# A third buffer for the query and key stacks, nine-column value tiles and attention without its loop

### What does this kernel compute?

```python
xn = layernorm(x)
Q, K, V = xn @ W_q + b_q, xn @ W_k + b_k, xn @ W_v + b_v      # 16 heads of 8
scores = (Qh @ Kh.T + Qh . rel_k[clip(k - q, -2, 2) + 2]) / sqrt(8)
attn = softmax(where(causal, scores, -1e9))
s = (attn @ Vh + attn . rel_v[clip(k - q, -2, 2) + 2]) @ W_o + b_o
probs = softmax(xn @ gate_w + gate_b)                          # 8 experts
mask = the two best experts of each token
g = silu(sum over those experts of relu(xn @ w1 + b1) @ w2 + b2)
out = x + s * g
```

### Which lines change?

It has four parts. The stacks get three buffers; batch n uses buffer n modulo 3, and the constant rows of the third are loaded in the first stage too (three more constant loads). On the queue of SyncE both halves of the stacks of b+2 are read right behind the second half of the maxima of b, before the stage loads, and wait only for the exponentials' matmuls of b-1. The value tile holds 9 columns a head in place of 32: a matmul still takes 32 columns as weights, and these now run into the values of the next heads, where zeros were; the rows of the result that come of them are not used. The loop over batches 4 to 27 is written out, so that all counts and addresses are constants.

```diff
-        q_st = [sb_up_to_1(f"q_st{i}", [P, H, S], BF16) for i in range(2)]
-        k_st = [sb_up_to_1(f"k_st{i}", [P, H, S], BF16) for i in range(2)]
+        q_st = [sb_up_to_1(f"q_st{i}", [P, H, S], BF16) for i in range(NST)]
+        k_st = [sb_up_to_1(f"k_st{i}", [P, H, S], BF16) for i in range(NST)]
...
-                    for i in range(2):
+                    for i in range(NST):
                         cst(q_st[i][0:PROD, :, :], c["c_stair_q"][:, None, :].to_broadcast([PROD, H, S]))
...
-    v_aug = [sb(f"v_aug{i}", [P, TT, H, 32]) for i in range(4)]
+    v_aug = [sb(f"v_aug{i}", [P, TT, H * VW + 32 - VW]) for i in range(4)]
...
-        for b in range(-3, 4):
-            one(b, b // 2, b % 4, b)
-        with eng.Fori(1, NB // 4 - 1) as j:
-            for u in range(4):
-                one(j * 4 + u, j * 2 + u // 2, u, None)
-        for b in range(NB - 4, NB + 2):
-            one(b, b // 2, b % 4, b)
+        for b in range(-3, NB + 2):
+            one(b, b // 2, b % 4)
...
                 if on[0]:
                     rows_of_max(0, 1)
+                if on[2]:
+                    n, v, hn, _ = at(2)
+                    if on[-1]:
+                        sp.wait_ge(exp_ps, b * NS)
+                    for half in range(2):
+                        sp.wait_ge(parts_out[v][half], hn * 16 + 16)
+                        stack(n, half)
+                if on[0]:
                     if on[-1]:
                         sp.wait_ge(scattered, b * 64)
                     load_stage(b)
-                if on[2]:
-                    n, v, hn, _ = at(2)
-                    if on[0]:
-                        sp.wait_ge(exp_ps, b * NS + 3)
-                    sp.wait_ge(parts_out[v][0], hn * 16 + 16)
-                    stack(0, v)
                 if on[1]:
                     rows_of_max(1, 0)
...
-                if on[2]:
-                    n, v, hn, _ = at(2)
-                    if on[0]:
-                        sp.wait_ge(exp_ps, b * NS + 6)
-                    sp.wait_ge(parts_out[v][1], hn * 16 + 16)
-                    stack(1, v)
...
-                            last = nc.tensor.matmul(ps_ctx[row:row + 32, gg * S:(gg + 1) * S], v_aug[w][:, 0, h, :],
+                            last = nc.tensor.matmul(ps_ctx[row:row + 32, gg * S:(gg + 1) * S], v_aug[w][:, 0, h * VW:h * VW + 32],
```

More of the change, by code:

```diff
@@ L51 @@
 LEAD = NEAR - 1
+NST = 3
 MAXROW = PROD + len(Q_PARTS) * D
@@ L512, in attention, with per_head @@
     NP = len(Q_PARTS)
+    VW = D + 1
+    def per_head(v):
+        return v[:, :, 0:H * VW].rearrange("p t (h d) -> p t h d", d=VW)
     q_st, k_st, near_mask, bias_col, rk_col, bv_col, rv_all, heads, cst_in = loaded
@@ L578, in attention @@
     part_p = sem("part_p")
-    stack_in = [[sem(f"stack_in{v}{h}") for h in range(2)] for v in range(2)]
+    stack_in = [[sem(f"stack_in{r}{h}") for h in range(2)] for r in range(NST)]
     parts_out = [[sem(f"parts_out{v}{h}") for h in range(2)] for v in range(2)]
@@ L613, in attention, with one @@
     NS = len(MAX_STEPS)
-    NCST = 6 + 1 + 2 * (2 + NEAR) + 2 + 2
+    NSTK = 2 * 16
+    NCST = 3 * NST + 1 + 2 * (2 + NEAR) + 2 + 2
     hd = "p (h d) -> p h d"
     def pipeline(eng, body):
-        def one(b, hb, u, known):
+        def one(b, hb, u):
             body(lambda k: (b + k, (u + k) % 2, hb + (u % 2 + k) // 2, (u + k) % 4),
-                 {k: known is None or 0 <= known + k < NB for k in range(-3, 5)})
-        for b in range(-3, 4):
-            one(b, b // 2, b % 4, b)
-        with eng.Fori(1, NB // 4 - 1) as j:
-            for u in range(4):
-                one(j * 4 + u, j * 2 + u // 2, u, None)
-        for b in range(NB - 4, NB + 2):
-            one(b, b // 2, b % 4, b)
+                 {k: 0 <= b + k < NB for k in range(-3, 5)})
+        for b in range(-3, NB + 2):
+            one(b, b // 2, b % 4)
     with nc.Block() as block:
@@ L633, in _, with stack @@
         def _(sp):
-            def stack(half, v):
+            def stack(n, half):
+                v, r = n % 2, n % NST
                 hs = slice(half * HH, (half + 1) * HH)
                 rows = slice(half * P // 2, (half + 1) * P // 2)
-                for w, st in enumerate((q_st[v], k_st[v])):
+                for w, st in enumerate((q_st[r], k_st[r])):
                     src = parts_dram[v][w, :, rows, :].rearrange("c (d h) q -> c d (h q)", d=D)
-                    sp.dma_start(st[PROD:MAXROW, hs, :].rearrange("r h q -> r (h q)"), src).then_inc(stack_in[v][half], 16)
+                    sp.dma_start(st[PROD:MAXROW, hs, :].rearrange("r h q -> r (h q)"), src).then_inc(stack_in[r][half], 16)
             def load_stage(n):
@@ L650, in rows_of_max @@
                     sp.wait_ge(mT_cp, n * 2 + half + 1)
-                    sp.dma_start(q_st[v][MAXROW:ROWS, half * HH:(half + 1) * HH, :], max_T[half][:]).then_inc(mrow_in[half], 16)
+                    sp.dma_start(q_st[n % NST][MAXROW:ROWS, half * HH:(half + 1) * HH, :], max_T[half][:]).then_inc(mrow_in[half], 16)
                 if on[0]:
                     rows_of_max(0, 1)
+                if on[2]:
[6 more added lines that the diff above has]
+                if on[0]:
                     if on[-1]:
@@ L670, in body @@
                         for half in range(2):
-                            sp.wait_ge(stack_in[v][half], hn * 2 * 16)
+                            sp.wait_ge(stack_in[(n - 2) % NST][half], ((n - 2) // NST + 1) * NSTK)
                     for half in range(2):
@@ L675, in body @@
                                      parts[v][rows].rearrange("p w c q -> p (w c) q")).then_inc(parts_out[v][half], 16)
-                if on[2]:
-                    n, v, hn, _ = at(2)
-                    if on[0]:
-                        sp.wait_ge(exp_ps, b * NS + 6)
-                    sp.wait_ge(parts_out[v][1], hn * 16 + 16)
-                    stack(1, v)
             pipeline(sp, body)
-        NSTK = 2 * 16
         @block.gpsimd
@@ L693, in _ @@
             for i in range(4):
-                nc.gpsimd.memset(v_aug[i][:, :, :, D:D + 1], 1.0).then_inc(zeroed, 1)
+                nc.gpsimd.memset(per_head(v_aug[i])[:, :, :, D:D + 1], 1.0).then_inc(zeroed, 1)
             nc.gpsimd.memset(pad_row[:], 0.0).then_inc(zeroed, 1)
@@ L804, in values @@
                         act.wait_ge(ctx_ps, (b - 1) * 2)
-                    nc.scalar.activation(v_aug[w][:, t, :, 0:D], X1[:, 0:E].rearrange(hd, d=D), ACT.Copy).then_inc(vaug_done, 1)
+                    nc.scalar.activation(per_head(v_aug[w])[:, t, :, 0:D], X1[:, 0:E].rearrange(hd, d=D), ACT.Copy).then_inc(vaug_done, 1)
                 def ctx_copy(k, half):
@@ L1088, in max_step @@
                     if s % 3 == 0:
-                        pe.wait_ge(stack_in[v][s // 3], hn * NSTK + NSTK)
+                        pe.wait_ge(stack_in[n % NST][s // 3], (n // NST + 1) * NSTK)
                     if s > 0 or on[0]:
                         pe.wait_ge(max_rd, n * NS + s)
-                    q, k = q_st[v], k_st[v]
+                    q, k = q_st[n % NST], k_st[n % NST]
                     if t == 1:
@@ L1111, in exp_step @@
                         pe.wait_ge(exp_done, b * NS + s)
-                    q, k = q_st[u], k_st[u]
+                    q, k = q_st[b % NST], k_st[b % NST]
                     if t == 0:
@@ L1143, in pv @@
                         else:
-                            last = nc.tensor.matmul(ps_ctx[row:row + 32, gg * S + P:(gg + 1) * S], v_aug[w][:, 1, h, :],
+                            last = nc.tensor.matmul(ps_ctx[row:row + 32, gg * S + P:(gg + 1) * S], v_aug[w][:, 1, h * VW:h * VW + 32],
                                                     probs[s][:, i * P:(i + 1) * P], start=False, stop=True,
```

### What does the profiler show before the change?

One profiled execution on the slowest core, in us unless ns is written; L12 is line 12 of the kernel. 1 busy time (PEld: TensorE's weight loads), 2 busy tenths in 40 slices (PEclk: granted clock), 3 DMA queues, 4 the chain that ended last, 5 costly groups with the idle time before them and its releaser, 6 DMA issues. The chain is left out here.

```text
span 1057.5 us, 25985 instructions
## 1 busy us (share of the span) xinstructions
PE 889.7 (84%) x8662; PEld 710.5 (67%) x8662; DVE 685.9 (65%) x1665; ACT 503.9 (48%) x920; POOL 550.9 (52%) x835
## 2 busy tenths in 40 slices
PE   2841689999999999999999999972999999999910
PEld 2840567676767766766776667641999999999910
DVE  6646367867787777868786877640555555555537
ACT  1210447676767666766666675550333333333311
POOL 1301336766666666656666675550465555555510
PEclk9999969999999999999999998895999999999965
DMA  8800325443435344444434353317122222222779
GB/s 221 208 4 0 105 78 143 121 130 105 141 103 140 101 124 120 123 118 113 130 108 127 103 145 96 109 44 219 50 68 75 70 70 72 70 70 70 209 194 297
DMA packets 150508, 121.45 MB, mean 115 GB/s; under 512 B 15612, under 2 KB 131996, under 8 KB 150464
## 3 DMA queue, kind: packets, MB, share of 16 engines
q1 hardware_dynamic: 137664, 98.94, 34.5%
q0 software_dynamic: 10496, 21.23, 6.7%
q10 hardware_dynamic: 2304, 0.72, 0.3%
HBM read 67.55 MB, written 52.50 MB: 114 GB/s over the span
## 5 line engine op out<-in xcount | busy, mean ns | idle before, releaser
L919 DVE TENSOR_REDUCE far_top<-ps_max 128x4 f32<-128x1024 f32 (+1 forms) x192 | 234.5, 1222 | 81.9 <-PE ps_max L1098 54.6
L771 ACT ACTIVATE probs<-ps_exp 128x1024 f32<-128x1024 f32 x192 | 196.7, 1024 | 179.9 <-PE ps_exp L1118 141.6
L1341 POOL DMA_INDIRECT outputs_dram<-y_sb,slots x144 | 156.0, 1083 | 147.7 <-DVE y_sb L1436 123.4
L743 POOL DMA_INDIRECT slots_dram<-stage,stage_pos x128 | 126.6, 989 | 61.3 <-issue 37.0
L1377 PEld LDWEIGHTS ps_y<-w_cur,hT 128*128 128x128 f32 x1152 | 139.8, 192 | 3.7
L1377 PE MATMUL ps_y<-w_cur,hT 128*128 128x128 f32 x1152 | 140.1, 275 | 0.0
L1365 PE MATMUL ps_h<-xT,w_cur 128*128 128x256 f32 x576 | 138.4, 384 | 0.6 <-ACT xT L1392 0.6
L1365 PEld LDWEIGHTS ps_h<-xT,w_cur 128*128 128x128 f32 x576 | 105.3, 193 | 12.5 <-ACT xT L1392 0.9
L1399 ACT ACTIVATE hT<-ps_h,w_cur 128x256 f32<-128x256 f32 x144 | 60.5, 471 | 100.8 <-PE ps_h L1365 100.8
L707 POOL TENSOR_TENSOR pv_near<-near_v,p_near 128x128 f32<-128x128 f32 x192 | 71.1, 404 | 56.4 <-ACT p_near L832 55.7
L1140 PE MATMUL ps_ctx<-probs,v_aug 128*32 128x256 f32 x1024 | 83.8, 400 | 0.0
(11 more groups left out here) (163 smaller groups left out, 1636.7 us busy)
## 6 DMA issues: line engine op xcount, KB each, us to landing
parts_dram<-parts SPq DMA_DIRECT2D x64, 384.0 KB, 5.3
q_st<-parts_dram SPq DMA_DIRECT2D x64, 192.0 KB
k_st<-parts_dram SPq DMA_DIRECT2D x64, 192.0 KB
slots<-slots_dram SPq DMA_DIRECT2D x72, 129.0 KB, 2.2
stage<-xn_dram SPq DMA_DIRECT2D x64, 128.0 KB, 3.3
xn_dram<-xn_chunk SPq DMA_DIRECT2D x16, 256.0 KB, 3.3
y_first<-outputs_dram SPq DMA_DIRECT2D x8, 512.0 KB, 7.4
y_second<-outputs_dram SPq DMA_DIRECT2D x8, 512.0 KB, 7.4
```

The costliest lines, as they stand in the source:

```text
L743: nc.gpsimd.indirect_dma_start(xd, bass.IndirectOffsetOnAxis(ap=stage_pos[:, t, s:s + 1], axis=0), stage[:, s, t, :], None).then_inc(scatt ...
L771: nc.scalar.activation(probs[s][:], ps_exp[:], ACT.Exp, scale=RS).then_inc(exp_done, 1)
L919: nc.vector.tensor_reduce(far_top[:, t, w * g:w * g + w], ps_max[:].rearrange("p (h k) -> p h k", h=w), AX.X, ALU.max).then_inc(max_rd, 1)
L1341: nc.gpsimd.indirect_dma_start(yd, bass.IndirectOffsetOnAxis(ap=slots[u][:, t, E:].bitcast(U32), axis=0), y_sb[u][:, t, :], None).then_inc ...
```

### How fast was the old version?

| | |
|---|---|
| median of three runs | 1065.96 us |
| the profiled execution | 1059.33 us |
| its span in the profile | 1057.5 us |
| mean granted TensorE clock | 0.935 |
| TensorE busy | 889.7 us (84%) |
| VectorE busy | 685.9 us (65%) |
| ScalarE busy | 503.9 us (48%) |
| GpSimd busy | 550.9 us (52%) |

### What happened to the run time?

Faster: a run takes 1.9% less time than it did.

The changed kernel takes 1039.76 us (median of ten runs, 1035.07 to 1042.86). The kernel before takes 1060.85 us over ten runs (1055.05 to 1076.2), the three of the table among them. The ratio is 0.9807, with a 95% interval of 0.9777 to 0.9838. Not only the median fell: the spread shrank from 21 to 8 us. The profiled execution took 1038.31 us, its span 1036.5 us.

A forecast was written before the change was run, and what follows sets the result against it. TensorE's own order was taken to set the pace, so only its idle time could be won: 1066 - 18 (stack wait) - 4 (loop) + 2 (constant loads) = 1046 us, between 1026 and 1063 us.

The forecast's parts named there:

- The stack wait (18 us): TensorE's waits for the second half of the key stacks, 18.1 us in 21 waits, should go with a third buffer: minus 18 us.
- The written-out loop (4 us): Writing out the loop over batches 4 to 27 removes register sums and address computation: minus 4 us.
- most of it is the same stack wait: Of the 31 us between looped and written-out bodies, most was taken as the stack wait already counted; 4 us were added.
- The pace of 16.7 us: Time per batch in the part already written out, batches 0 to 2, against 18.0 us in the looped bodies.
- The lower bound of 1026 us: Whole kernel's time if the early batches' pace of 16.7 us held.
- the prediction's own 31 us: All of the difference between 18.0 us looped and 16.7 us written-out batches, over 24 batches.
- The 1037 us for "no idle left at all": Whole kernel's time if TensorE had no idle left: 32 batches at 0.9 us less each.
- The third load of constants (2 us): Three more constant loads in the first stage, for the third buffer: plus 2 us.
- The rival of the prediction,: 24 more bodies of code fetched, engines starve some 1 us a batch beyond the stacks' gain: near 1078 us; slower by over 1%: 0.07.
- The nine-column values: Nine-column value tiles leave the matmuls their shape and count: no change.

### Why was the prediction right, and where its steps were not?

**The sum.** It was 1066 - 18 - 4 + 2 = 1046 us, a ratio of 0.981; measured were 1039.76 us and 0.9807. The range held, and "faster by over 1%" was right. That the ratio fits to the third digit is luck: the term for the loop was a third of what it was worth, the sum had no term for TensorE's clock, and it missed a loss of some 5 us on the other side.

**The stack wait (18 us).** The step "this wait should go" was right: TensorE waited 18.1 us in 21 waits for the second half of the key stacks before, and 1.6 us once after. Its worth depends on the loop. With that half sent ahead of the write of the parts, and nothing else changed, the kernel took 1051.96 us against 1060.64 us, 8.7 us less (ratio 0.9935, 0.9892 to 0.9978). With the loop written out too it took 1032.21 us against 1048.66 us for the written-out loop alone, 16.5 us less, close to the 18. **The reason given was wrong.** It was that the half is sent for late since its buffer comes free late. What held it back was its place on SyncE's queue, behind 768 KB of parts being written. This is the kernel before from 405 to 420 us: the last matmuls that read the old content of the buffer, then SyncE's queue, and last TensorE's matmul that waits for the half:

```profile
406.98 0.61 PE L1122 MATMUL ps_exp<-q_st,k_st 116*128 116x128 bf16 x8
...
408.10 1.37 SPq L674 DMA_DIRECT2D parts_dram<-parts  x2
...
409.65 1.18 SPq L639 DMA_DIRECT2D q_st<-parts_dram  x1
...
410.87 1.65 SPq L639 DMA_DIRECT2D k_st<-parts_dram  x1
...
418.94 0.40 PE L1095 MATMUL ps_max<-k_st,q_st 113*128 113x128 bf16 x4 [1.04 <-DMA k_st<-parts_dram]
```

The buffer was free at 407.59 us, before the write was sent at 408.10 us. The reads go out right behind the write, from 409.65 us, and 8.1 us pass from the key stack's issue to the matmul. Three buffers in the old order, with the loop written out, left a wait of 14.3 us and took 1047.78 us, as the written-out loop alone did (1048.66 us). Two buffers with the second half sent ahead of the write left 1.4 us.

**The written-out loop (4 us).** The term was three times too small. Alone it gave 12 us (1048.66 against 1060.64 us, ratio 0.9904); a loop of two rounds put into the changed kernel cost 7.2 us (1046.93 against 1039.76 us); and with the second half sent early and two buffers it was worth 19.8 us (1051.96 to 1032.21 us). The step that failed is "most of it is the same stack wait". A body is cut here from one `near_diff` of VectorE to the next, 31 in all. With the stack waits gone in both, a looped body takes 17.06 us and a written-out one 16.85 us, 5 us over 24 bodies, so for the bodies themselves 4 us was a fair size. What it left out are pauses where a round of the loop begins: with the early second half in the loop, two of its six round starts had a pause of over 4 us on TensorE and bodies of 27.24 and 24.04 us where 17.1 is usual, 17 us in that execution; with twelve bodies to a round, the second round began with one of 25.69 us. No trace of a written-out kernel has such a body. In the first of these two kernels the two rounds that paused are those, the loop's first round aside, in which the instruction queues moved code (9 packets in each), and they moved none in the other three; that the pause is a fetch of code after the jump back is thus likely, and not shown by a run of its own. The traced execution of the kernel before has no such pause either; whether its slower executions, up to 1072.76 us, have them isn't known. The bodies at full clock between the sixth and the 27th took 17.6 us in it and 17.25 us written out, where the stack wait was 18.1 and 12.7 us.

**The pace of 16.7 us.** It was read from GpSimd's padding rows of batches 0 to 2 as that of written-out code. Cut by `near_diff`, the written-out bodies of batches 1 to 3 took 16.75, 17.11 and 17.02 us, and the first of them has 203 matmuls where the others have 209 or 210. The lower bound of 1026 us rests on this pace, and on all batches, though only 24 are in the loop: with the prediction's own 31 us for those it would be 1035 us. The 1037 us for "no idle left at all" was no floor, since TensorE's busy time fell too: the kernel with two buffers, the loop written out and the second half early took 1032.21 us.

**What the sum had no term for: TensorE's clock.** The prediction took idle time as all that can be won. Of the 22.5 us that the change won over 31 bodies, 14.45 us are TensorE's busy time for the same matmuls. Before, nine bodies between the second and the 29th held a stretch at 1.2 GHz, after the change two. Those nine took 19.0 us on average, the bodies at full clock between the sixth and the 27th 17.6 us; seven fewer at 1.4 us are 9.5 us, and the last full body fell from 19.41 us (mean clock 0.82) to 16.27 us (1.00). In one trace each, kernels that still wait 12 to 18 us for the stacks have nine, eight and five such bodies, the five that don't have two to four. That is an association and no more: the traces with eight and five are of the slowest of ten runs, and in the fastest kernel (1032.21 us) the clock fell twice with no stack wait near it. Busy times and clock of the kernel before around one fall:

```profile
core 0: us, PE busy (x) PEld busy (x) DVE busy (x) ACT busy (x) POOL busy (x), PEclk, DMA share, GB/s
463.00:467.00 4.00, 3.89 (x50) 2.66 (x48) 3.24 (x11) 2.91 (x7) 0.88 (x3) 1.00 0.82 215
467.00:471.00 4.00, 4.00 (x38) 3.09 (x36) 1.48 (x4) 2.49 (x3) 2.60 (x6) 0.70 0.55 146
470.00:472.00 2.00, 2.00 (x18) 2.00 (x16) 1.38 (x2) 0.56 (x1) 1.56 (x2) 0.50 0.47 100
```

The engine was busy 3.89 of the 4 us ahead of the fall, and at 470 to 472 us it ran at 0.50 of full speed. The Trainium skill, "TensorE: Matmul & The Clock Gate", section "HAM oscillation — how this bites in real kernels", tells of a kernel that lost its clock again and again in waits for DMA; here the falls grew fewer with those waits, but none of the short waits can be shown to have caused one.

**The third load of constants (2 us).** No cost is seen. The kernel with three buffers and a loop of two rounds reached its first `near_diff` at 136.31 us, the kernel before at 136.56 us; the other kernels, with two buffers or three, came between 137.9 and 139.4 us.

**What was missed on the other side.** The change also put the stage loads behind the stacks. GpSimd's scatters then waited 84.3 us for them (4.7 us before), its later operations slid, and from there VectorE's short ones stood still. This is the timeline of the kernel after, 399.3 to 418 us:

```profile
405.46 2.22 POOL L704 TENSOR_TENSOR pv_near<-near_v,p_near 128x128 f32<-128x128 f32 x6
...
407.17 1.66 DVE L929 TENSOR_TENSOR row_max<-far_top,near_top 128x16 f32<-128x16 f32 x1
407.64 1.11 POOL L711 TENSOR_TENSOR rem<-qk,parts 128x512 f32<-128x512 f32 x1
...
417.02 0.16 DVE L929 TENSOR_TENSOR row_max<-far_top,near_top 128x16 f32<-128x16 f32 x1
```

`row_max` took 1.66 us, and 0.16 us ten microseconds later, where it met no such operation of GpSimd; its mean in the attention was 0.327 us before, 0.483 us after, and 0.344 us once the stage loads stood first again. It is on the way to the row maxima, so among the bodies at full clock seven took 17.7 to 18.2 us and five 17.15 to 17.4 us, where the others with as many matmuls took 16.77 to 17.03 us. The Trainium skill, "SBUF — State Buffer", section "Who interferes with whom", says that a VectorE instruction with two SBUF inputs contends with a GpSimd instruction that reads SBUF. The trace agrees: both operations around `row_max` read SBUF, and it ended at 408.83 us, just behind the second one, which ended at 408.75 us. With the stage loads back ahead, the changed kernel took 1034.61 us, 5 us less, and the bodies of 17.9 us were gone.

**The rival of the prediction,** that the engines would starve on code fetched instead of repeated, did not come for written-out code. The instruction queue moved 0.95 MB and not 0.41 MB, at 0.4% of the DMA engines' time, and no body paused for it:

```profile
q8 instruction: 58, 0.95, 0.4%
```

Where waits for code seem to have come is in the kernels that keep a loop, at the start of a round.

**The nine-column values** changed nothing to be seen, as forecast: the matmul that reads them took 396 ns after and 400 ns before. No run has them alone.

**Main cause, outright:** the gain comes from sending the second half of the stacks ahead of the write of the parts (8.7 us alone, with two buffers and the loop kept) and from writing the loop out (12 us alone). With two buffers, both together took 1032.21 us against 1060.18 us, 28 us less, more than the sum of the two. The changed kernel has both and ends 21 us lower; about 5 us of the difference are the stage loads that it put back. The third buffer, which the change needed for its own order, is needed for neither.

### What carries over to other kernels?

When a transfer lands late, look first at what stands ahead of it on its queue and how much that moves, and only then for another buffer: here one move of a read ahead of a 768 KB write took away the wait (1.4 us left) as a third buffer with a new order did (1.6 us left). Try each part of a change alone and with the others: the early read gave 8.7 us with the loop kept and 16.5 us without it. A new order on a queue has losers too; follow each transfer that went back (here the stage loads) to what it releases and what that then falls on. And where TensorE is nearly full, compare its busy time for the same matmuls, with the granted clock, before counting idle time alone.

### What did the runs show of the hardware that was not expected?

- The granted clock of TensorE fell to half for short stretches in bodies in which it was busy 18.2 to 18.5 us of 18.5 to 19.9 us, and also where it had been busy 5.85 of the 6 us before; one such stretch cost a body 1.4 to 1.6 us.
- The start of a loop's round sometimes cost a pause of 2.9 to 4.4 us on TensorE with no releaser named, and 7 to 10 us of the body with the clock that fell behind it. In the loop of six rounds with the early second half it came in the two rounds, beside the first, in which the instruction queues moved code (9 packets in each on one queue), and in none of the three in which they moved none. The kernel before spreads over 26 us in 31 runs, the written-out kernel with the early second half over 1 us in four.
- A VectorE operation on 128x16 elements took 1.66 us beside GpSimd operations that read SBUF, and 0.16 us without them.
